# Issuing the key transfers of a fused attention kernel from ScalarE's queue instead of SP's

### What is the reference?

```python
def _L1_attn_ref(inputs, W_q, W_k, W_v, W_o, b_o):
    B, S, D, U = (8, 512, 64, 32)
    Q = jnp.einsum('bsd,du->bsu', inputs, W_q)
    K = jnp.einsum('bsd,du->bsu', inputs, W_k)
    V = jnp.einsum('bsd,du->bsu', inputs, W_v)
    scale = 1.0 / jnp.sqrt(jnp.asarray(U, dtype=inputs.dtype))
    attn = jnp.einsum('bqu,bku->bqk', Q, K) * scale
    w = jax.nn.softmax(attn, axis=-1)
    out = jnp.einsum('bqk,bku->bqu', w, V)
    return jnp.einsum('bsu,ud->bsd', out, W_o) + b_o + inputs
...
t = _to_tokens(x)
t = t + _L1_attn_ref(_ln_t(t), L1_attn_W_q, L1_attn_W_k, L1_attn_W_v, L1_attn_W_o, L1_attn_b_o)
```

### Which lines change?

The four transfers of "spread" that write `ks` are issued by ScalarE at its own place in the same list, behind the same wait for `m_used`. The three that write `qs` stay on SP. All seven still count on the same semaphore.

```diff
                     elif kind == "spread":
                         sp.wait_ge(m_used, place.m(place.after))
-                        q_lo, k_both, k_hi, q_hi = slice(0, U), slice(U, 3 * U), slice(2 * U, 3 * U), slice(3 * U, P)
+                        q_lo, q_hi = slice(0, U), slice(3 * U, P)
                         for j, part in enumerate((q_hi, q_hi, q_lo)):
                             sp.dma_start(qs[par][j * U:(j + 1) * U, 0:S], parts[part].rearrange("u c h i -> u (c h i)")).then_inc(qk_ready, 16)
-                        for to, part in ((slice(0, 2 * U), k_both), (slice(2 * U, KS), k_hi)):
-                            for h in range(2):
-                                sp.dma_start(ks[par][to, h * HALF:(h + 1) * HALF].rearrange("u (c i) -> u c i", i=QW), parts[part, :, h, :]).then_inc(qk_ready, 16)
...
+                    elif kind == "spread":
+                        act.wait_ge(m_used, place.m(place.after))
+                        k_both, k_hi = slice(U, 3 * U), slice(2 * U, 3 * U)
+                        for to, part in ((slice(0, 2 * U), k_both), (slice(2 * U, KS), k_hi)):
+                            for h in range(2):
+                                act.dma_start(ks[par][to, h * HALF:(h + 1) * HALF].rearrange("u (c i) -> u c i", i=QW), parts[part, :, h, :]).then_inc(qk_ready, 16)
```

### What did one profiled run look like?

One profiled execution on the slowest core, in us unless ns is written; L12 is line 12 of the kernel. 1 busy time (PEld: TensorE's weight loads), 2 busy tenths in 40 slices (PEclk: granted clock), 3 DMA queues, 4 the chain that ended last, 5 costly groups with the idle time before them and its releaser, 6 DMA issues. The chain is left out here.

```text
span 6534.4 us, 130832 instructions
## 1 busy us (share of the span) xinstructions
PE 6258.1 (96%) x50614; PEld 2411.2 (37%) x50614; DVE 4436.4 (68%) x8406; ACT 4471.5 (68%) x10256; POOL 4787.0 (73%) x3347
## 2 busy tenths in 40 slices
PE   5999999999999999999999999999999998999999
PEld 1333333333333333333333333333333333444443
DVE  5877677777777777777777777777777634666665
ACT  1677777777777777777777777777777774666665
POOL 2788888888888888888888888888888882333322
PEclk7999999999999999999999999999999998999999
DMA  2111111111111111111111111111111012444443
GB/s 40 23 38 38 38 38 38 38 38 38 38 38 38 38 36 37 37 36 38 36 38 38 38 38 38 38 38 38 38 38 38 23 33 76 105 105 107 107 104 92
DMA packets 299465, 312.53 MB, mean 48 GB/s; under 512 B 217192, under 2 KB 274928, under 8 KB 294752
## 3 DMA queue, kind: packets, MB, share of 16 engines
q1 hardware_dynamic: 281952, 252.77, 16.6%
q0 software_dynamic: 16896, 51.40, 3.9%
HBM read 162.23 MB, written 77.18 MB: 37 GB/s over the span
## 5 line engine op out<-in xcount | busy, mean ns | idle before, releaser
L572 DVE TENSOR_REDUCE part_max<-bank 128x1 f32<-128x448 f32 x5600 | 3177.7, 616 | 971.9 <-PE bank L762 950.4
L705 ACT ACTIVATE probs<-bank 128x392 f32<-128x392 f32 x6400 | 2755.1, 501 | 1063.8 <-PE bank L769 1053.6
L479 POOL TENSOR_TENSOR psum<-probs 128x784 f32<-128x784 f32 x1024 | 1912.9, 1868 | 274.0 <-ACT probs L705 261.5
L762 PE MATMUL bank<-ks,qs 96*128 96x448 f16 x5600 | 2008.4, 359 | 91.6 <-DMA ks<-parts 54.5
L769 PE MATMUL bank<-qs,ks 98*128 98x392 f16 x6400 | 1978.2, 332 | 69.4 <-ACT probs L705 56.6
L482 POOL TENSOR_TENSOR psum<-psum,probs 128x784 f32<-128x784 f32 x1024 | 1896.8, 1852 | 148.9 <-POOL psum L479 3.0
L778 PE MATMUL bank<-probs,vs 128*32 128x392 f32 x12288 | 1562.0, 500 | 3.4 <-POOL psum L482 3.4
L780 PE MATMUL bank<-psum,ones 128*32 128x392 f32 x4096 | 1548.4, 501 | 0.0
L762 PEld LDWEIGHTS bank<-ks,qs 96*128 96x128 f16 x5600 | 544.7, 97 | 1292.5 <-DVE part_max L572 610.3
L769 PEld LDWEIGHTS bank<-qs,ks 98*128 98x128 f16 x6400 | 615.6, 98 | 866.5 <-ACT probs L705 557.5
L1090 ACT ACTIVATE h<-l_bank,xin 128x392 f32<-128x392 f32 x1024 | 637.7, 673 | 415.4 <-PE l_bank L1184 415.4
(11 more groups left out here) (152 smaller groups left out, 5413.4 us busy)
## 6 DMA issues: line engine op xcount, KB each, us to landing
xin<-in_x_dram SPq DMA_DIRECT2D x64, 784.0 KB, 8.4
xs<-x_dram SPq DMA_DIRECT2D x512, 98.0 KB, 2.5
xpk<-in_x_dram SPq DMA_DIRECT2D x64, 392.0 KB, 12.7
feat<-xn POOLq DMA_DIRECT2D x32, 784.0 KB, 5.8
t_dram<-t SPq DMA_DIRECT2D x32, 784.0 KB, 3.4
x_dram<-xn SPq DMA_DIRECT2D x32, 784.0 KB, 4.9
res<-t_dram SPq DMA_DIRECT2D x256, 98.0 KB, 2.7
out_dram<-fin POOLq DMA_DIRECT2D x256, 98.0 KB, 2.8
```

Source lines behind the costliest of these rows:

```text
L479: gp.tensor_tensor(into, one, two, ALU.add).then_inc(sum_part, 1)
L572: v.tensor_reduce(part_max[:, b, m:m + 1], m_bank[place.bank()][:, 0:MW], AX.X, ALU.max).then_inc(m_used, 1)
L705: s.activation(probs[:, held(c, k), :], s_bank[n % 3][:, 0:2 * QW], ACT.Exp, scale=scale).then_inc(p_ready, 1)
L762: mm(m_bank[place.bank()][:, 0:MW], qs[par][0:KS, b * P:(b + 1) * P], ks[par][0:KS, m * MW:(m + 1) * MW], start=True, stop=True).then_inc( ...
```

### How long did it take before?

| what | value |
|---|---|
| median of 3 runs | 6535.29 us (6534.69 to 6536.93) |
| the profiled execution: its own time, its span | 6536.22 us, 6534.4 us |
| TensorE (PE) busy | 6258.1 us, 96% |
| VectorE (DVE) busy | 4436.4 us, 68% |
| ScalarE (ACT) busy | 4471.5 us, 68% |
| GpSimd (POOL) busy | 4787.0 us, 73% |
| mean granted clock of TensorE | 0.988 |

### What happened to the run time?

Run time went up by 1.2%.

The kernel with the change takes 6610.76 us (median of 4 runs, 6605.48 to 6616.68) against 6534.99 us before: a ratio of 1.0119, 95% interval 1.0107 to 1.013. It is 76 us slower, 2.4 us for each of the 32 images. The forecast was 6526 us, with a range up to 6560.

The account below looks back on a forecast made before the run. It took TensorE to bound the attention stage: 1.5 us of key wait saved less 1.2 us of ScalarE lateness, 0.3 us an image, about 10 us in 32 images, perhaps slightly more from the first: 6526 us, range 6500 to 6560.

Parts of the forecast that it names:

- where the kernel is bound: In the attention stage TensorE sets the time, busy for 96% of the span, in an order fixed by the program.
- a shorter wait for keys would be time won: TensorE's 54.5 us wait for keys in 31 waits was the gain's ceiling, about 1.5 us in each but the longest.
- ScalarE would be late and TensorE would wait for it: Of 3.15 us of issues before the third exponential, 1.94 are free; the other 1.2 us reach TensorE.
- the cost of an issue: Each of the four key issues would cost ScalarE what it cost SP, 0.79 us, 3.15 us in all.
- strongest way to the other side: Two queues hinder each other, 1.2 us per ScalarE issue, 2.9 us late, about 6579 us; slower by over 0.2%: 0.23.
- half a microsecond's earlier landing: Keys start about 1.3 us earlier, but DMA engines are full, so the last landing moves by some 0.5 us.
- a microsecond or two of gain: In the first image, perhaps a microsecond or two more saved, beyond about 10 us in 32 images.
- lateness turned into time one for one: At TensorE's wait for keys, 1.5 us saved less 1.2 us lost by ScalarE's lateness leaves 0.3 us an image.
- The forecast's own 3.7 us: How far behind the release of the transfers the forecast had ScalarE's third exponential start.

### Why was the prediction wrong?

**The main cause.** The four key issues hold ScalarE, and the exponential behind them starts 4.75 us behind the release of the transfers instead of 0.5 us. TensorE stands 2.2 us for it in the image shown and in the median of the 31 images behind the first, and beside each of these standstills its granted clock falls to half. Two runs show it. With all transfers left on SP and ScalarE held by five idle copies (the exponential 4.83 us behind the release), the kernel took 6609.3 us, as slow as the changed one (6610.8 us). With the change in place and TensorE's gap filled by ten matmuls that feed nothing, it took 6561.1 us, and the mean clock was 0.988 again instead of 0.976. Of the 80.5 us between the two profiled spans, 61 are longer busy time of the same matmuls, and 19 are idle time.

**Right: where the kernel is bound. Wrong: that a shorter wait for keys would be time won.** TensorE did wait 54.5 us for the keys, and that wait went, down to the 15.7 us of the first image. But it went because TensorE came later, not because the keys came sooner: with the transfers left on SP and ScalarE held by the five copies it went as well, to 8.6 us.

**Right in kind: ScalarE would be late and TensorE would wait for it.** The forecast placed the issues between the second and third of three exponentials and said that ScalarE had 1.94 us free there. With two issues on ScalarE instead of four (1.56 us), TensorE's wait for ScalarE stayed at 56.0 us (56.6 before).

**Wrong size: the cost of an issue.** The forecast took SP's 0.79 us for each issue on ScalarE, 3.15 us in all. They took 1.17 us each, 4.68 us in all, in the image shown (median 4.69). This is nearly the 1.2 us that the forecast named in its strongest way to the other side, at 6579 us, outside its own range. The reason is not ScalarE: with the queries issued only after the keys, the same four issues took 2.72 us, and the kernel 6536.7 us, no different from before. What the two queues share shows in the sums: on SP alone the seven issues lasted 5.04 us, on both queues side by side 4.69 us. They were taken at about the same pace either way, and ScalarE's four lasted as long as all seven. The Trainium skill, DMA: Bandwidth & Descriptors, section "Issuing engines are not separate DMA queues", says that transfers from all engines run on the same 16 DMA engines, and that issuing from several "will only save the time on the sequencer it takes to initiate the DMA". On the first point this case agrees: the DMA share was already at 1.07 and 1.10 while the keys flew before, and at 1.01 and 1.12 after. On the second it got little: 0.35 us off the 5.04 that the seven issues lasted, and ScalarE paid 4.68 for it. Whether it is SP's issues or the full DMA engines that hold ScalarE's issues back was not tried apart and is open; the fourth took 1.52 us although SP had issued its last query a microsecond before it began.

**Wrong: half a microsecond's earlier landing.** In the changed kernel the last key landed 8.1 us behind the release, before 8.3 us (medians of the 31 images behind the first): 0.2 us sooner. In the first image, for which the forecast had added a microsecond or two of gain, it landed 15.5 us behind the release instead of 8.0, and TensorE's wait there rose from 8.4 to 15.7 us; SP, free of the keys, had issued a load of images before ScalarE came to its last key, and that this load held the key up is likely but was not tried. With two small key transfers on ScalarE and the other two on SP, the wait for keys rose from 54.5 to 60.9 us and the kernel took 6545.3 us. The forecast had read the full DMA engines rightly and still granted the change a gain.

**The step that failed most: lateness turned into time one for one, and the clock put at nothing.** At 1.2 us an issue the forecast put 6579 us, 44 us of idle time from 2.9 us late less a wait of 1.5 us. The issues were nearly that long and the kernel came out 32 us above that, yet with only 19 us more idle time: the other 61 us are the clock, for which the forecast had no term at all. After the standstill the granted clock was 0.50 in one 2 us window and 0.66 in the next, and three value matmuls side by side took 0.88 us instead of 0.53. The Trainium skill, TensorE: Matmul & The Clock Gate, section "HAM oscillation — how this bites in real kernels", describes waits between bursts of matmuls after which the engine starts each time at the lower clock. This trace agrees that a wait brings the lower clock, image by image; here the fall came between 0.7 us before and 2.1 us after TensorE's next matmul, so that in the image shown some matmuls still ran at the full clock. The term has an edge. With the exponential held to 3.05 us behind the release the kernel took 6531.7 us and the clock fell beside the standstill in none of 31 images; with 3.94 us it took 6552.6 us and the clock fell in 17; with 4.83 us it took 6609.3 us and the clock fell in all 31. The forecast's own 3.7 us lies between the first two, and its 6526 us had no allowance for it.

### What carries over to other kernels?

Moving issues to a compute engine's queue spends that engine's time in its program order: look up in the timeline how long it is idle at that very place, and price an issue as it is beside the issues that stay, not as it was alone. If the DMA engines are already full while the data fly, expect little of a second queue; here it brought the last key 0.2 us sooner. A wait that disappears is no gain by itself: look whether the data came sooner or the waiting engine came later. And price a new standstill of TensorE not only by its length: if the clock falls beside it, the matmuls after it can cost more than the gap, as here (61 us against 19); a trace with the granted clock of that stretch shows this at once.

### What was not expected of the hardware?

- Two queues issued seven transfers in 4.69 us, one queue in 5.04 us; beside SP an issue on ScalarE had a median of 927 ns, alone 661 ns. ScalarE's third and fourth issues were the slow ones (1.49 and 1.52 us), although SP had finished its own queries at 1238.10, while the third was under way and before the fourth began at 1239.1.
- An issue on ScalarE overlaps the exponential ahead of it in its program: the first began at 1235.94, while that exponential ran from 1236.07 to 1236.56. What waits is the instruction behind the issues.
- The loss is not linear in the hold: 0.89 us more cost 21 us (from three copies to four), and another 0.89 us cost 57 us (from four to five). What grows is the number of images in which the clock falls: none, 17, 31.
